# Layer 1 attention: head sums moved behind two bank reads in local rounds, query slots turned at steps 26 and 28, third output turned back at step 30

### Which function is being tuned?

```python
def local_gqa_attn(x, wq, wk, wv, wo):
    q = split_heads(x @ wq, H)
    k = split_heads(x @ wk, KVH)
    v = split_heads(x @ wv, KVH)
    q, k = (rope(q, BASE_L), rope(k, BASE_L))
    q, k = (qk_norm(q), qk_norm(k))
    k, v = (repeat_kv(k), repeat_kv(v))
    i = jnp.arange(x.shape[1])
    diff = i[:, None] - i[None, :]
    mask = (diff >= 0) & (diff < WIN)
    return merge_heads(sdpa(q, k, v, mask)) @ wo
...
x = hidden
x = x + global_latent_attn(rmsnorm(x, norm1_w), g_wq, g_kv_down, g_k_up, g_v_up, g_wo)
x = x + local_gqa_attn(rmsnorm(x, norm2_w), l_wq, l_wk, l_wv, l_wo)
```

### What does the change do?

In `shared_uses` the order of three uses at the end of every round changes: query slots 1 and 2 of the next round are turned at steps 26 and 28, and the third output of the own round is turned back at step 30. On VectorE, in the rounds whose own attention is local, the scaling of the input goes from step 2 to step 3, the sum over the heads (and the subtraction that ends the even half of the rotation) from step 13 to 15, the first guess and the first two Newton steps from 15 to 16, and the third Newton step from 16 to 17. In a step, bank reads stand ahead of this work. No instruction is added or taken out.

```diff
         if is_local(r):
             steps = [(0, "heads", own, 3), (2, "back", old, 3), (4, "heads", own, 4), (6, "input", new, 0),
                      (8, "project", new, 0), (10, "project", new, 1), (12, "att", old, 0), (14, "back", own, 0),
-                     (16, "out", old, 0), (19, "back", own, 1), (24, "heads", new, 0), (26, "back", own, 2),
-                     (28, "heads", new, 1), (30, "heads", new, 2)]
+                     (16, "out", old, 0), (19, "back", own, 1), (24, "heads", new, 0), (26, "heads", new, 1),
+                     (28, "heads", new, 2), (30, "back", own, 2)]
         else:
...
-                     (26, "back", own, 2), (28, "heads", new, 1), (30, "heads", new, 2)]
+                     (26, "heads", new, 1), (28, "heads", new, 2), (30, "back", own, 2)]
...
-                            if n == (2 if local else 6):
+                            if n == (3 if local else 6):
                                 scale_input(x)
...
-                            if n == (13 if local else 17):
+                            if n == (15 if local else 17):
                                 sum_heads()
-                            if n == (15 if local else 18):
+                            if n == (16 if local else 18):
                                 guess_roots(x)
                                 better_roots(2 if local else 3)
-                            if local and n == 16:
+                            if local and n == 17:
                                 better_roots(1)
```

### What does the profiler show before the change?

How to read it: one execution, slowest core, us unless ns; L and a number is a source line. 1 busy time by engine, 2 the same in 40 slices (tenths; PEclk the granted TensorE clock), 3 DMA queues, 4 the chain that set the end, 5 groups by cost and what they waited for, 6 DMA issues and landing times. The chain is left out here.

```text
span 2279.2 us, 41139 instructions
## 1 busy us (share of the span) xinstructions
PE 2129.2 (93%) x15812; PEld 1401.9 (62%) x15812; DVE 1449.6 (64%) x3302; ACT 1208.5 (53%) x1796; POOL 1046.3 (46%) x982
## 2 busy tenths in 40 slices
PE   6999999999999999998999999959999999998997
PEld 4555565555655565556888888833444446666777
DVE  5677757777587757873756665646466365677633
ACT  3555535555355544553333333257787877765653
POOL 2777757877587766776223232433333231110001
PEclk9999999999999999999999999979999999999999
DMA  2000000000000000011000000000000000003001
GB/s 79 1 1 1 1 1 1 1 1 2 1 1 1 1 1 1 1 40 34 6 1 1 1 1 1 1 1 1 1 1 1 1 1 1 2 9 75 1 1 38
DMA packets 36197, 18.17 MB, mean 8 GB/s; under 512 B 16666, under 2 KB 33828, under 8 KB 36004
## 3 DMA queue, kind: packets, MB, share of 16 engines
q1 hardware_dynamic: 36004, 15.54, 2.7%
HBM read 13.44 MB, written 2.10 MB: 7 GB/s over the span
## 5 line engine op out<-in xcount | busy, mean ns | idle before, releaser
L318 POOL TENSOR_TENSOR a_first<-a_first,a_ring 128x512 f32<-128x512 f32 (+3 forms) x352 | 557.2, 1583 | 254.5 <-PE a_o_ps L542 217.4
L1973 ACT ACTIVATE g_probsT<-g_s_ps 128x1024 f32<-128x1024 f32 (+2 forms) x448 | 368.5, 869 | 130.6 <-PE g_s_ps L1844 74.8
L676 ACT ACTIVATE a_ring<-a_st 128x768 f32<-128x768 f32 (+1 forms) x256 | 228.6, 918 | 85.9 <-PE a_st L527 84.2
L773 DVE TENSOR_REDUCE a_part_max<-a_mx 128x2 f32<-128x1024 f32 x128 | 156.4, 1222 | 131.5 <-PE a_mx L490 130.1
L796 DVE RECIPROCAL a_row_inv<-a_row_inv 128x256 f32<-128x256 f32 x128 | 218.6, 1732 | 24.0 <-ACT a_row_inv L664 24.0
L542 PE MATMUL a_o_ps<-a_ring,a_v 128*64 128x512 f32 (+3 forms) x1280 | 226.4, 474 | 1.5 <-POOL a_ring L300 1.4
L1243 ACT ACTIVATE m_silu<-m_up,m_b 128x512 f32<-128x512 f32 x160 | 109.6, 687 | 219.7 <-PE m_up L1178 218.2
L1875 PE MATMUL g_o_ps<-g_probsT,g_values 128*32 128x512 f32 (+5 forms) x2688 | 202.3, 412 | 5.8 <-POOL g_probsT L1708 5.6
L1708 POOL TENSOR_SCALAR_AFFINE_SELECT g_probsT<-g_probsT 128x512 f32<-128x512 f32 x128 | 87.7, 688 | 236.1 <-ACT g_probsT L1973 235.9
L1844 PE MATMUL g_s_ps<-g_qT,g_kT 64*128 64x512 f32 (+3 forms) x896 | 171.1, 428 | 20.1 <-ACT g_probsT L1973 14.3
L1100 POOL TENSOR_TENSOR m_acc<-m_acc,m_part 128x512 f32<-128x512 f32 x54 | 69.6, 1289 | 220.1 <-DVE m_part L1400 219.7
(11 more groups left out here) (344 smaller groups left out, 4253.2 us busy)
## 6 DMA issues: line engine op xcount, KB each, us to landing
m_w<-in_L_ffn_rw SPq DMA_DIRECT2D x2, 1024.0 KB, 8.9
s_w<-in_L_ffn_w SPq DMA_DIRECT2D x1, 2048.0 KB, 8.8
s_w<-in_L_ffn_w SPq DMA_DIRECT2D x4, 512.0 KB, 9.5
out_x<-x SPq DMA_DIRECT2D x8, 256.0 KB, 2.3
m_w<-in_L_ffn_rw SPq DMA_DIRECT2D x2, 512.0 KB, 6.1
x<-in_L_attn_x SPq DMA_DIRECT2D x2, 256.0 KB, 3.1
a_outT<-in_L_attn_w_k SPq DMA_DIRECT2D x1, 512.0 KB, 5.5
a_outT<-in_L_attn_w_q SPq DMA_DIRECT2D x1, 512.0 KB, 6.3
```

The source lines that it names most:

```text
L318: pool.tensor_tensor(total[:, h, q:q + w], total[:, h, q:q + w], probs_of(n, u)[:, h, off:off + w], ALU.add).then_inc(added, 1)
L676: act.activation(probs_of(n, u)[:, :, 0:w], st_ps[u % 2][:, :, 0:w], ACT.Exp).then_inc(exp_done, 1)
L773: last = dve.tensor_reduce(part_max[:, i, :], mx_ps[:], AX.X, ALU.max)
L1973: act.activation(out, src.rearrange("p k (j n) -> p k j n", j=at_once), ACT.Exp, scale=float(HD) ** -0.5).then_inc(exp_done, 1)
```

### What were the times without the change?

| | before |
|---|---|
| time, median of 3 | 2278.17 us (2277.6 to 2278.27) |
| profiled execution, its own time | 2280.93 us |
| its span | 2279.2 us |
| PE busy | 2129.2 us, 93% |
| DVE busy | 1449.6 us, 64% |
| ACT busy | 1208.5 us, 53% |
| POOL busy | 1046.3 us, 46% |
| granted TensorE clock, mean | 0.983 |

### What happened to the run time?

New time over old: 0.9953, so close to no change.

| | before | after |
|---|---|---|
| time, median | 2278.22 us (2277.6 to 2281.76, 6 runs) | 2267.89 us (2267.46 to 2269.61, 6 runs) |
| ratio | | 0.9953, 95% interval 0.9943 to 0.9964 |
| profiled execution, its own time | 2280.93 us | 2267.46 us |
| its span | 2279.2 us | 2265.7 us |

The account below looks back on a forecast made before the run. TensorE's idle time was taken to cost, as ScalarE's exponents wait for it in local rounds. Terms 4.8 + 1.3 - 1.8 + 2.0 + 0.9 + 0.5 = 7.7 us, taken as 7.0: 2271.2 us, range 2267.5 to 2275.0.

Parts of the forecast that it names:

- local transitions: Over three hand-overs between local rounds, taking query slot 2's read off the next scores' path: 0.9 us counted of 2.2 us wait.
- The output projection's wait behind the reduction: Middle of local rounds 4, 5, 6: TensorE's 1.58 us wait for a bank should go, 4.8 us in all.
- The wait behind the first output read: In local rounds, the first output read moves ahead of the root steps, so 1.3 us of waiting go.
- what comes back: Second output read moves behind two Newton steps and the guess; TensorE waits some 0.6 us there, 1.8 us lost in all.
- Scaling the input later: In local rounds, scaling the input a step later lets the second `back` read go first: 2.0 us gained.
- Global transitions: In global rounds, the same wait for the query read, 0.5 us, should go entirely.
- The work moved to step 30: Eight transposes and short reads at the end of rounds, claimed to have nothing waiting closely behind; no cost or gain counted.
- The other side: Later sums and roots hold up step 22's copy slots; exponents slip 2 to 3 us in three rounds: about 2279 us.

### Why was the prediction right in its direction and range, and too small in its size?

Forecast were 2271.2 us, 7.0 us less than before, within 2267.5 to 2275.0; measured were 2267.89 us, 10.3 us less. **The main cause** of the gain is that VectorE, which reads the shared banks in the order of its program, now reads them ahead of work whose result is needed only later. TensorE stood still for those reads in three local rounds. With the sums and the roots moved behind them and nothing else, the kernel took 2273.47 us, 4.8 us less than 2278.24; with only the input scaling moved behind one, 2275.53 us, 2.7 us less. The second cause is the order of banks at the end of the rounds: alone it gave 2274.03 us, 4.2 us less. The measured time lies only 0.4 us inside the lower end of the range, and that it lies inside is partly luck: one counted term gave nothing, one place counted as 0 gave 2.1 us, and local transitions gave 2.4 us for 0.9. Term by term, from the starts of ScalarE's exponents in the traces:

- **The output projection's wait behind the reduction, 4.8 us.** Right: the exponents gained 1.65 us at step 18 in each of three rounds, 4.95 us (the matmuls had been idle 1.58 us, the weight loads 1.85 us, of which 0.20 us stay).
- **The wait behind the first output read, 1.3 us, and what comes back, -1.8 us.** 1.46 us were gained. Lost again were 1.3 us instead of 1.8, and mostly elsewhere: behind the second output read, where I had put all of it, 0.4 us (a wait of 0.19 us each), and 0.9 us where the key slots came too late for TensorE in rounds 5 and 6 (0.8 us of waits in the trace after), as the roots and what hangs on them end later.
- **Scaling the input later, 2.0 us.** Mis-sized: 2.65 us. I had taken the idle time of the matmuls (0.67 us each); the exponents moved by 0.89 us each, the idle time of the weight loads (0.91 us).
- **Local transitions, 0.9 us.** Mis-sized: 2.4 us. I had argued that ScalarE is busy almost without a gap there and so has little to gain. It was busy, but with both query reads behind the last exponents and idle for 1.03 us after them; with the reads put first that idle time directly follows the exponents, and 0.95 us of each transition went, for 0.14 us lost ahead of it (3.29 us from the exponents of step 30 to those of step 0 before, 2.34 us with the new order alone).
- **Global transitions, 0.5 us.** Failed: nothing was gained. The wait of TensorE's weight loads there, 0.43 us before and 0.33 us for another read after, lay beside five exponents that ScalarE ran in 4.69 us without a gap, before and after. It was a wait of an engine that was not the limit in this place.
- **"The work moved to step 30 ... with nothing waiting closely behind them", counted as 0.** Failed: in the last round it gained 0.5 us, and it filled TensorE's idle time ahead of the last transposes (1.86 us before, 0.59 us after). Before, the clock fell to its lower level there (0.57 granted over the 4 us behind the wait), and after it stayed at 1.00. That gave another 1.6 us behind the last exponent: 0.4 us up to the last transposes of the output, and 1.1 us from there to the next stage, where sixteen matmuls took 2.72 us before and 2.04 us after. With the bank order alone changed both are there; with only VectorE's work moved neither is.
- **The other side, slots held up by 2 to 3 us a round.** That way was there, at 0.4 us in two rounds. A much worse one was next to it: with the sums alone moved and the root steps left where they were, the kernel took 2285.64 us, 7.4 us more than before, as the first output read then had both ahead of it and TensorE waited 3.06 us for it.

The measured terms add up to 12.3 us (4.95 + 1.46 - 1.3 + 2.65 + 2.4 + 0.5 + 1.6), where the forecast had 7.7 us.

What stays open: the traces of before and after have 12.3 us between them in local rounds and the end, the medians 10.3 us. Stretches at the lower clock elsewhere differ from run to run (in the 29 runs beside the experiments the kernel before took 2274.28 to 2281.46 us), and which share of the 1.6 us at the end belongs in the median was not measured.

The Trainium skill, "TensorE: Matmul & The Clock Gate", section "What's actually happening", says that the throttled state is the default and activity releases it. The traces agree in that the clock fell in or just behind TensorE's waits of 1.86 and 3.08 us and not at the same place once the wait was 0.59 us; that a wait of 3.06 us once left it at 1.00 shows that the length of the wait alone does not settle it.

### What carries over to other kernels?

When engines pass work through shared buffers, write down for each in-order engine what stands ahead of each read that frees a buffer, and move work that is needed only later behind it; move a whole chain, since half of it moved (sums without roots) landed in front of the next read and cost more than it had saved. Price a TensorE wait by the idle time ahead of its weight loads, less what the same loads have when they wait for nobody (0.20 to 0.25 us here, nothing where the transposes then run in one piece), and only where the consumer behind it (here ScalarE's exponents) has a gap at that point. At a hand-over, look at the order of the consumer's own program: its reads before its last work can be worth more than the wait that they end.

### What did the runs show of the hardware that had not been expected?

The same instruction of VectorE, the root guess on 128 x 160 integers (L2080), took 0.24, 0.40, 0.47 or 1.60 us in local rounds. The three longer ones each ended 0.10 us after GpSimd's addition of the rotation: 1900.58 against 1900.48 us after, 1901.61 against 1901.51 before, 1902.49 against 1902.39 with the sums alone moved. The 0.24 us are from the kernel with the roots alone moved, in which the addition ended at 1898.61 us and the guess began at 1899.62 us (timeline of round 4):

```profile
1896.61 1.99 POOL L1701 TENSOR_TENSOR g_turned<-g_part 128x640 f32<-128x640 f32 x1 [3.29 <-DVE g_ssq L2074]
...
1899.62 0.24 DVE L2080 TENSOR_SCALAR g_rs<-g_ssq 128x160 int32<-128x160 int32 x1
```

So the guess is held up by the other engine, although in the program it waits for no semaphore of GpSimd, and the profile counts the time as VectorE's busy time. The Trainium skill, "SBUF — State Buffer", section "Who interferes with whom", says that a VectorE instruction in a two-port mode, which a `tensor_scalar` can be in, and a GpSimd instruction lock each other out: the one that issues first holds the shared ports to its end. By that rule, these ends agree; that the guess is in such a mode no trace shows. In the whole change the guess stands behind the first output read and starts when GpSimd has only 0.30 us left, so the hold-up costs 0.16 us there (0.40 - 0.24).

TensorE's clock can differ between two executions of one kernel at the same wait: granted 1.00 in one and 0.52 in the other over the 7 us from 1906 us, with waits of 3.06 and 3.08 us, in two traces of the kernel with the sums alone moved. That made the loss of its three local rounds 3.0 us in one and 9.8 us in the other.
